# Reordering the opening of an attention and feed-forward kernel, and moving one group's final result to another engine

## The edit

In VectorE's list the statistics of chunk 4 move from behind `maxima(1)` to behind `max_rows(0)`, and those of chunk 5, which lay around `max_rows(0)`, all behind it; `set_up_root` moves ahead. GpSimd takes the roots for the input statistics and the second batch norm earlier, and the product with `bn2` and the three scaled diagonals pass from VectorE to it (`scale_diagonals`). TensorE's and ScalarE's lists are put in another order to go with that. ScalarE scales the fold row in unit (3, 9) instead of (3, 7). Group 2's result passes from TensorE and VectorE to GpSimd, group 0's starts before the last group's root, and the stores are 7 instead of 9.

```diff
...
 assert sum(PRODUCTS_AHEAD) + sum(PRODUCTS_AT) == (NG - 1) * TPC * TERMS
-DOWN_AFTER, Z_COPY_AFTER, Z_TURN_AT, LAST_TURN_AT = 6, 15, (19, 31), (6, 8, 10)
-RESULT_AT = (43, 44, 49)
+DOWN_AFTER, Z_COPY_AFTER, Z_TURN_AT, LAST_TURN_AT = 6, 15, (19, 31, 44), (6, 8, 10)
+RESULT_AT = ()
...
 WP_SCALED_AT, WP_HIGH_AT, WP_LOW_AT = (1, 10), (1, 13), (2, 10)
-FC_HIGH_AT, FC_LOW_AT, FOLD_AT, FOLD_SCALE_AT = (2, 14), (3, 4), (3, 5), (3, 7)
+FC_HIGH_AT, FC_LOW_AT, FOLD_AT, FOLD_SCALE_AT = (2, 14), (3, 4), (3, 5), (3, 9)
...
-RESULTS_POOL = 2
+RESULTS_POOL = 3
...
 set_dve = sem("set_dve")
 set_pe = sem("set_pe")
 set_pool = sem("set_pool")
+scale_step = sem("scale_step")
 bn_var_ready = sem("bn_var_ready")
 w1_ready = sem("w1_ready")
 tau_ready = sem("tau_ready")
...
 sp.wait_ge(out_pool, TPC)
 store(0, TPC)
-sp.wait_ge(out_dve, TPC // 2)
+sp.wait_ge(out_pool, 2 * TPC)
+store(TPC, TPC)
+sp.wait_ge(out_dve, 1)
+store((NG - 1) * TPC, 1)
+sp.wait_ge(out_pool, 2 * TPC + TPC // 2)
 store(2 * TPC, TPC // 2)
-sp.wait_ge(out_pool, TPC + TPC // 2)
-store(TPC, TPC // 2)
-sp.wait_ge(out_pool, 2 * TPC)
-store(TPC + TPC // 2, TPC // 2)
+sp.wait_ge(out_dve, 2)
+store((NG - 1) * TPC + 1, 1)
 sp.wait_ge(out_dve, TPC)
+store((NG - 1) * TPC + 2, TPC // 2)
+sp.wait_ge(out_pool, 3 * TPC)
 store(2 * TPC + TPC // 2, TPC // 2)
-for t in range(TPC):
-  sp.wait_ge(out_dve, TPC + t + 1)
-  store((NG - 1) * TPC + t, 1)
-sp.wait_ge(stored, 16 * (5 + TPC))
+sp.wait_ge(stored, 16 * 7)
 @block.tensor
 def _(pe):
...
 def set_up_scales():
+  pe.wait_ge(scale_step, 1 + KT)
   pe.wait_ge(tau_ready, 1)
   pe.wait_ge(qkv_scaled, NCH - 1)
   for k in range(KT):
...
   first_maxima(0, 2, 2)
   first_maxima(1, 0, TPC)
   turn_stacks(2)
+  first_maxima(2, 0, 2)
   qkv_products(4)
-  first_maxima(2, 0, 2)
   turn_stacks(3)
   first_maxima(2, 2, 2)
   first_maxima(3, 0, 2)
   qkv_products(5)
   first_maxima(3, 2, 2)
-  qkv_products(6)
   max_rows(0)
-  turn_stacks(4)
   early_scores(0)
   early_scores(1)
   early_values(0)
   early_values(1)
-  first_maxima(4, 0, 2)
   early_values(2)
   early_values(3)
+  early_values(4)
+  turn_stacks(4)
+  qkv_products(6)
+  early_values(5)
+  first_maxima(4, 0, 2)
+  early_values(6)
   turn_stacks(5)
   qkv_products(7)
-  early_values(4)
+  early_values(7)
   first_maxima(4, 2, 2)
-  early_values(5)
+  early_values(8)
   first_maxima(5, 0, 2)
-  early_values(6)
+  early_values(9)
   first_maxima(5, 2, 2)
-  early_values(7)
+  early_values(10)
   turn_stacks(6)
-  early_values(8)
   first_maxima(6, 0, 2)
-  early_values(9)
+  set_up_scales()
+  early_values(11)
+  first_maxima(6, 2, 2)
   turn_stacks(7)
-  set_up_scales()
-  first_maxima(6, 2, 2)
-  early_values(10)
+  early_values(12)
   first_maxima(7, 0, 2)
-  early_values(11)
-  early_values(12)
+  early_values(13)
   first_maxima(7, 2, 2)
   pe.wait_ge(v_lo, NCH)
-  early_values(13)
   early_values(14)
   max_rows(1)
   scores(0)
...
 stack_q(3)
 high_v(3)
 copy_stacks(3)
-scale_qkv(4)
-high_v(4)
-stack_k(4)
-copy_stacks(4)
 early_exponentials(0)
 early_exponentials(1)
 early_exponentials(2)
+scale_qkv(4)
+high_v(4)
+early_exponentials(3)
+early_exponentials(4)
+stack_k(4)
+early_exponentials(5)
+copy_stacks(4)
 scale_qkv(5)
+early_exponentials(6)
 high_v(5)
-early_exponentials(3)
 stack_k(5)
-early_exponentials(4)
+early_exponentials(7)
 copy_stacks(5)
-early_exponentials(5)
+early_exponentials(8)
 scale_qkv(6)
 high_v(6)
-early_exponentials(6)
+early_exponentials(9)
 scale_qkv(7)
+early_exponentials(10)
+stack_k(6)
+early_exponentials(11)
+copy_stacks(6)
 high_v(7)
-early_exponentials(7)
-stack_k(6)
-early_exponentials(8)
-copy_stacks(6)
 stack_k(7)
-early_exponentials(9)
+early_exponentials(12)
 copy_stacks(7)
-early_exponentials(10)
 skip_tile(0, 0)
-early_exponentials(11)
+early_exponentials(13)
 skip_tile(0, 1)
-early_exponentials(12)
+early_exponentials(14)
 skip_tile(0, 2)
-early_exponentials(13)
+early_exponentials(15)
 skip_tile(0, 3)
-early_exponentials(14)
-early_exponentials(15)
 skip_high(0)
 for n in range(UNITS):
   unit(n)
...
           apply_absolute_value=True)
   v.tensor_reduce(tops[:, 1:2], raw_f, AX.X, ALU.max, apply_absolute_value=True)
   link(v.tensor_copy(tops[:, 3:4], sc[:, 3:4]))
+  v.wait_ge(scale_step, 1)
+  v.tensor_reduce(tops[:, 2:3], binv[:, 1:4], AX.X, ALU.max, apply_absolute_value=True)
   link(v.memset(tops[0:2 * QK, 3:4], 1.0 / SKIP_SCALE))
-  v.wait_ge(set_pool, 2)
-  link(v.tensor_tensor(binv[:, 1:4], binv[:, 1:4], bn2[:, 0, :], ALU.mult))
-  v.tensor_reduce(tops[:, 2:3], binv[:, 1:4], AX.X, ALU.max, apply_absolute_value=True)
-  for k in range(KT):
-    last = v.tensor_scalar(diag_bn[:, k, :], ident[:, :], binv[:, 1 + k:2 + k], None, ALU.mult)
-  link(last)
   v.sem_inc(tau_ready, 1)
 def set_up_tops():
...
 def copy_zt(q):
   v.wait_ge(zt_ready, q + 1)
+  if q >= 2:
+    v.wait_ge(spread_pool, (q - 1) * TPC)
   v.tensor_copy(ztok[:, q % 2, :, :].rearrange("p t a -> p (t a)"),
          ps[:, TURN_BANK, Z_AT:Z_AT + TPC * DR]).then_inc(zt_copied, 1)
...
       copy_zt(q - 2)
     split_u(q)
   copy_u(NG - 1)
+  copy_zt(NG - 2)
   for q in range(RESULTS_POOL, NG):
     results(q)
...
 stats(3)
 maxima(0)
 maxima(1)
-stats(4)
 maxima(2)
+set_up_root()
 maxima(3)
 max_parts(0)
-sums(5)
 max_rows(0)
-moments(5)
-input_variance(5)
-attention_variance(5)
-set_up_root()
+stats(4)
+stats(5)
 stats(6)
 stats(7)
 maxima(4)
+set_up_scales()
 maxima(5)
-set_up_scales()
 maxima(6)
 set_up_tops()
 maxima(7)
...
   g.tensor_tensor(xm_lo[:, tiles, PD:C], skip[:, :, :], xm_hi[:, tiles, PD:C],
           ALU.subtract).then_inc(skip_lo, 1)
+def scale_diagonals():
+  g.wait_ge(set_pool, 2)
+  g.tensor_tensor(binv[:, 1:4], binv[:, 1:4], bn2[:, 0, :], ALU.mult).then_inc(scale_step, 1)
+  g.wait_ge(scale_step, 1)
+  for k in range(KT):
+    g.tensor_scalar(diag_bn[:, k, :], ident[:, :], binv[:, 1 + k:2 + k], None, ALU.mult).then_inc(scale_step, 1)
 def shift_residual(q):
   g.wait_ge(shift_step, 1)
...
     g.wait_ge(out_pool, q * TPC)
   for t in range(TPC):
     g.tensor_tensor(spread[:, t, :].rearrange("p (a b) -> p a b", b=DB), p2_row[:, :].rearrange("p (a b) -> p a b", b=DB),
-            ztok[:, q, t, :].unsqueeze(2).to_broadcast([P, DR, DB]), ALU.mult).then_inc(spread_pool, 1)
+            ztok[:, q % 2, t, :].unsqueeze(2).to_broadcast([P, DR, DB]), ALU.mult).then_inc(spread_pool, 1)
   for t in range(TPC):
     g.wait_ge(spread_pool, q * TPC + t + 1)
     g.tensor_tensor(xtok[:, q, t, :], spread[:, t, :], xtok[:, q, t, :], ALU.add).then_inc(out_pool, 1)
...
 bias_qk(3)
 split_qk(3)
 low_v(2)
+rstd_input()
+low_v(3)
+skip_scales()
+g.wait_ge(bn_var_ready, 2)
+root(binv[:, 1:4], bvar[:, 1:4], expo[:, 0:3]).then_inc(set_pool, 1)
 rstd_a(4)
-low_v(3)
+scale_diagonals()
 bias_qk(4)
 split_qk(4)
+rstd_a(5)
 low_v(4)
-rstd_input()
-skip_scales()
-rstd_a(5)
-g.wait_ge(bn_var_ready, 2)
-root(binv[:, 1:4], bvar[:, 1:4], expo[:, 0:3]).then_inc(set_pool, 1)
 bias_qk(5)
 split_qk(5)
 rstd_a(6)
...
 rstd_c(0, 0)
 rstd_c(1, 1)
 rstd_c(2, 0)
+results(0)
 rstd_c(3, 1)
 g.wait_ge(u_split, NG * 4)
-results(0)
 results(1)
+results(2)
 # ---- launch: eight cores; each takes one image and, of its positions, the queries of one half ----
```

## The computation

```python
# x: (4, 384, 64, 64); _ln_c: layer norm over channels, _ln_t: over the last axis
def conv(x):                                   # x = _ln_c(input)
    x_attn, x_skip = x[:, :96], x[:, 96:]
    xn = layer_norm(x_attn) * ln_w + ln_b
    q, k, v = split(bn1(w_qkv @ xn))           # 16, 16, 96 channels
    attn = softmax(q.T @ k * 16 ** -0.5)       # 4096 x 4096 per image
    out = v @ attn.T
    return bn2(w_proj @ relu(concat(out, x_skip)))
x = x + conv(_ln_c(x))
t = tokens(x)                                  # (4, 4096, 384)
w_fc, w_proj = kron(c_fc_1, c_fc_2), kron(c_proj_1, c_proj_2)
t = t + gelu(_ln_t(t) @ w_fc.T) @ w_proj.T     # 384 -> 1536 -> 384
```

## Where the time went without the edit

| | |
|---|---|
| time, median of 3 runs | 266.02 us (265.64 to 266.37) |
| the profiled execution: its time | 266.34 us |
| its span on the slowest core | 264.5 us |
| TensorE matmul busy | 234.9 us (89%) |
| VectorE busy | 199.6 us (75%) |
| ScalarE busy | 189.9 us (72%) |
| GpSimd busy | 166.9 us (63%) |
| TensorE busy from 42 to 75 us into the span, by stretch | 15.90 of 16.00 (46 to 62), 11.91 of 13.00 (62 to 75) |
| TensorE's share of the chain that ended last | 73% |

### Its profile

One profiled execution on the slowest core, in us unless ns is written; L12 is line 12 of the kernel. 1 busy time (PEld: TensorE's weight loads), 2 busy tenths in 40 slices (PEclk: granted clock), 3 DMA queues, 4 the chain that ended last, 5 costly groups with the idle time before them and its releaser, 6 DMA issues.

```text
span 264.5 us, 5939 instructions; the slowest of 8 cores (261.3 to 264.5 us)
## 1 busy us (share of the span) xinstructions
PE 234.9 (89%) x2240; PEld 163.2 (62%) x2240; DVE 199.6 (75%) x543; ACT 189.9 (72%) x298; POOL 166.9 (63%) x140
## 2 busy tenths in 40 slices
PE   1449897999989999999999999997999999998891
PEld 0437454887846767777776787785789554543230
DVE  3779979958799889778888787874458898968141
ACT  2057862676888789989899898977955676758940
POOL 1156766664079789987989879896967010102990
PEclk9999999999999999999999999999999999999997
DMA  5999999000000000510003400016004300000057
GB/s 119 216 269 282 280 226 169 14 0 2 0 2 0 2 0 5 94 30 0 2 2 55 66 2 0 4 17 105 2 2 66 53 2 0 4 0 1 2 206 270
DMA packets 13710, 17.03 MB, mean 64 GB/s; under 512 B 3473, under 2 KB 12818, under 8 KB 13682
## 3 DMA queue, kind: packets, MB, share of 16 engines
q1 hardware_dynamic: 11424, 13.44, 20.3%
q0 software_dynamic: 2112, 3.15, 7.4%
q10 hardware_dynamic: 146, 0.07, 0.1%
HBM read 10.36 MB, written 3.15 MB: 51 GB/s over the span
## 4 chain that ended last, share of the span: by engine, by line
PE 73%; DVE 11%; DMA 5%; issue 3%; SPq 3%; ACT 3%; POOL 1%; DVEq 0%; ACTq 0%
PE ps L626 9%; PE ps L733 9%; PE ps L571 7%; PE ps L661 6%; PE ps L659 6%; PE ps L663 6%; PE ps L656 5%; DMA wide<-in_x 5%; PE ps L610 5%; PE ps L767 4%; PE ps L758 4%; PE ps L582 3%; DVE mxp L1311 2%; PE ps L791 2%; PE ps L544 2%
## 5 line engine op out<-in xcount | busy, mean ns | idle before, releaser
L1647 POOL TENSOR_TENSOR pool<-pool 128x1024 f16<-128x1024 f32 x46 | 99.7, 2192 | 17.2 <-ACT pool L1000 16.9
L1306 DVE TENSOR_REDUCE mxp<-ps 128x1 f32<-128x512 f32 x96 | 64.5, 690 | 11.3 <-PE ps L571 9.4
L1000 ACT ACTIVATE pool<-ps 128x1024 f32<-128x1024 f32 x56 | 56.9, 1034 | 1.3 <-PE ps L626 1.3
L996 ACT ACTIVATE pool<-ps 128x1024 f16<-128x1024 f32 x46 | 47.4, 1031 | 12.6 <-PE ps L626 12.5
L659 PE MATMUL ps<-vs,pool 128*128 128x97 f16 x368 | 52.8, 206 | 0.4 <-DVEq L1235 0.4
L661 PE MATMUL ps<-vs,pool 128*128 128x96 f16 x368 | 52.7, 207 | 0.0
L663 PE MATMUL ps<-vs,pool 128*128 128x97 f16 x368 | 52.6, 205 | 0.0
L1038 ACT ACTIVATE pool<-ps,gelu_scale 128x512 f32<-128x512 f32 x48 | 31.2, 692 | 13.0 <-PE ps L758 12.9
L661 PEld LDWEIGHTS ps<-vs,pool 128*128 128x128 f16 x368 | 35.8, 97 | 6.8
L659 PEld LDWEIGHTS ps<-vs,pool 128*128 128x128 f16 x368 | 35.6, 97 | 5.8 <-issue 0.9
L571 PE MATMUL ps<-ks,qs 96*128 96x512 bf16 x96 | 36.5, 382 | 0.9 <-DVE mxp L1306 0.8
(11 more groups left out here) (181 smaller groups left out, 452.2 us busy)
## 6 DMA issues: line engine op xcount, KB each, us to landing
xtok<-in_xtok SPq DMA_DIRECT2D x7, 768.0 KB, 14.2
xtok<-shift_row POOLq DMA_DIRECT2D x4, 768.0 KB, 6.7
wide<-in_x SPq DMA_DIRECT2D x8, 192.0 KB, 13.6
out<-xtok SPq DMA_DIRECT2D x4, 384.0 KB, 3.3
xtok<-in_xtok SPq DMA_DIRECT2D x4, 192.0 KB, 4.5
out<-xtok SPq DMA_DIRECT2D x1, 768.0 KB, 4.1
out<-xtok SPq DMA_DIRECT2D x4, 192.0 KB, 3.1
wp_raw<-in_w_proj_t SPq DMA_DIRECT2D x1, 576.0 KB, 9.0
```

Of the source, the lines that this page charges most:

```text
L996: act.activation(p_hi[:, i % RING, :].rearrange("p (h n) -> p h n", h=KPU), scores, ACT.Exp, scale=SCALE).then_inc(high_act, 1)
L1000: act.activation(p32[:, i % RING, :].rearrange("p (h n) -> p h n", h=KPU), scores, ACT.Exp, scale=SCALE).then_inc(exp_done, 1)
L1306: v.tensor_reduce(mxp[:, t, c:c + 1], ps[:, MAX_BANKS[n % 2], :], AX.X, ALU.max).then_inc(mx_free, 1)
L1647: g.tensor_tensor(p_lo[:, i % RING, :], p32[:, i % RING, :], p_hi[:, i % RING, :], ALU.subtract).then_inc(low_pool, 1)
```

## Expected

It took the middle as bound by TensorE with the others in step, so an opening shift counts one for one. +2.2 - 1.5 - 1.8 = -1.1 gave 264.9 us, 262.0 to 267.2 in 8 of 10 cases.

## On the chip

Slower: a run takes 1.6% more time than it did.

| | before | changed |
|---|---|---|
| time, median of 4 runs | 265.83 us (265.58 to 266.37) | 270.19 us (269.23 to 270.75) |
| ratio, 95% interval | 1 | 1.0157 (1.0124 to 1.0191) |
| profiled execution: time, span of the slowest core | 266.34, 264.5 us | 270.27, 268.5 us |
| TensorE matmul / VectorE / ScalarE / GpSimd busy | 234.9 / 199.6 / 189.9 / 166.9 us | 233.9 / 200.1 / 189.5 / 176.9 us |

What follows compares the result with a forecast made beforehand.

Steps and rivals of the forecast that it cites:

- the slower way that the prediction named: Opening: key preparation, exponentials and reductions wait for one another, losing 4.5 us, giving 267.2 us; chance of any slower result 0.26.
- An earlier start of the first value tiles: Opening: the shift row's copy, no longer behind chunk 5's statistics, starts about 1.6 us before 44.24.
- An opening longer by 2.2 us in sum: Opening: second shift rows, at 72.40 us before, come 1 to 3 us later through new waits; taken as +2.2.
- The fold row scaled two units later: Middle: VectorE's largest value is there two units later, sparing the wait of ScalarE and then TensorE; -1.5 us.
- The end: Stores: one or two left instead of a queue, and TensorE drops four result products for one turning; -1.8 us.

## Looking back

### Why the prediction was wrong

The prediction said 264.9 us, faster by 1.1 us; the changed kernel takes 270.19 us where the kernel before takes 265.83, slower by 4.4 us. It also lies above the slower way that the prediction named, an opening that loses 4.5 us and ends at 267.2. By its terms:

- **An earlier start of the first value tiles, 1.6 us: right.** From the first shift rows' transposes to the first early score 2.5 us became 0.9 to 1.1 us on every core.
- **An opening longer by 2.2 us in sum: this is the step that failed.** The mechanism, engines that wait for one another in the new order, was named rightly; its size was not. Between the transposes of the first and the second shift rows 28.5 to 30.2 us became 34.2 to 34.9, so the loss is about 4.2 us on most cores. What the estimate lacked is how the waits follow on each other. TensorE turns chunk 4 (transposes its stacked keys) behind five value tiles, and ScalarE scales chunk 5 behind that turning, so chunk 5 can be turned only 5 us after chunk 4. TensorE has two value tiles to cover this and waits 1.15 us. VectorE then starts 2.0 us of reductions for the weight scales in front of chunk 5's maxima, and TensorE waits 1.35 and 0.22 us for VectorE, 0.69 us for chunk 6's keys, and 1.05 us in front of the second shift rows. With only VectorE's weight scales moved behind chunk 5's maxima the kernel took 268.64 us. With chunk 4's statistics and the opening lists of TensorE and ScalarE put back it took 266.26 us, and with both together 263.6 us.
- **TensorE's clock: not in the sum at all, a second miss.** In the changed kernel the granted clock fell to 0.62 to 0.82 between 75 and 80 us on all 8 cores and to 0.50, the 1.2 GHz level, until past 85 us on two of them; before, it was 1.00 there on all. The stretch behind the second shift rows takes 130.9 us at a granted clock of 1.00 (with the opening put back, on all cores), 132.3 to 132.5 us on six cores of the changed kernel and 134.6 us on two, whose spans of 268.5 and 268.3 us are the longest. The clock so costs 1.4 to 3.7 us. Filling the waits around the second shift rows with products that nothing reads kept the clock there and brought that stretch to 130.9 us on all cores, but the time stayed at 271.2 us: in its profile the clock of two cores fell at the earlier wait for VectorE, and the opening took them 37.1 and 38.5 us where the others took 34.2 to 34.8. The waits do not decide it alone: with the weight scales moved later, all cores had the same last two waits, of 1.05 and 0.51 us, and only four of the eight lost the clock. The Trainium skill, TensorE: Matmul & The Clock Gate, section A second HAM failure mode: psum-queue depth-cycling, says of another kernel that TensorE idles shortly and often between groups of matmuls there, and that its clock goes back and forth between the two levels. This case's trace agrees, with waits of 0.22 to 1.35 us in front of the fall at 75 us.
- **The fold row scaled two units later, 1.5 us: right, and too small.** ScalarE no longer stands idle until VectorE has its largest value. With the opening put back, so that the middle differs from the kernel before in this alone, that stretch fell from 132.95 us (seven of eight cores) to 130.93 us (all), by 2.0 us. In the changed kernel itself the clock hid it. ScalarE's scale of the fold row on core 3, before and then changed, where it has no wait in front:

```profile
180.19 0.62 ACT L1029 ACTIVATE fold<-fold,sc 128x384 f32<-128x384 f32 x1 [2.96 <-DVEq L1259]
```

```profile
186.05 0.62 ACT L1032 ACTIVATE fold<-fold,sc 128x384 f32<-128x384 f32 x1
```

- **The end, 1.8 us: right in direction, half its size.** From the last down product's copy to the end 9.4 to 9.8 us became 8.3 to 8.6, about 1.2 us. The feed-forward stretch in front of it grew from 49.7 to 50.0 us, although four result products left TensorE for one turning, so 0.9 us remain. What grew is the part between the third and the last turning of the feed-forward input: 10.2 us became 10.9 on all eight cores, and TensorE now waits 0.6 us for VectorE in front of the last one. Group 0's result on GpSimd, moved ahead, runs just then, and beside it VectorE's instructions take longer. On core 3, before (a cast of the split for the third group, the next fold, the last turning) and then changed:

```profile
230.84 0.22 DVE L1461 CAST us<-uf 128x128 f16<-128x128 f32 x1
...
235.79 0.60 DVE L1439 SCALAR_TENSOR_TENSOR wide<-xtok,cmv,fold 128x384 f32<-128x384 f32 x1
...
244.08 0.42 PE L745 MATMUL ps<-ident_h,us 128*96 128x128 f16 x4
```

```profile
233.47 3.29 POOL L1636 TENSOR_TENSOR pool<-p_row,ztok 128x384 f32<-128x384 f32 x4 [0.27 <-DVE ztok L1475]
234.32 0.88 DVE L1460 CAST us<-uf 128x128 f16<-128x128 f32 x1
...
238.71 1.34 DVE L1438 SCALAR_TENSOR_TENSOR wide<-xtok,cmv,fold 128x384 f32<-128x384 f32 x1
...
247.75 0.42 PE L748 MATMUL ps<-ident_h,us 128*96 128x128 f16 x4 [0.59 <-DVE us L1462]
```

  The two casts took 0.77 and 0.88 us instead of 0.23 and 0.22, the difference behind them 0.94 instead of 0.28, and the fold 1.34 instead of 0.60. The Trainium skill, SBUF — State Buffer, section Who interferes with whom, says that a VectorE instruction with two SBUF inputs contends with a GpSimd instruction that reads SBUF; the fold and the difference agree. The casts have one input and grew as well. That GpSimd's work is the cause is argued from the times alone, as no run here moved it by itself.

The two gains came to 2.9 us in these stretches where 3.3 had been forecast. That is partly luck, as one was larger and the other smaller than forecast.

**The main cause of the measured time** is the new order of the opening: with the whole opening put back and everything else kept, the kernel took 263.46 us, ratio 0.9898 (0.9871 to 0.9926), where the changed one has 1.0157. So the opening, with the clock that falls behind its waits, costs 6.7 us (270.19 - 263.46), and the later fold scale and the new end, alone, gain 2.4 us (265.83 - 263.46). With the terms as measured by stretch the sum is 265.8 + 4.2 + 1.4 to 3.7 - 2.0 - 0.9 = 268.5 to 270.8 us, around the 270.2 measured. Without the clock it is 267.1 us, close to the 267.2 of the slower way that the prediction named, so what lies beyond that is the clock. The late statistics of chunk 4 alone are not the cause: with them alone put back the kernel took 270.99 us. The diagonals that GpSimd took over cost nothing that shows: with them kept, and chunk 4's statistics, the two lists and the place of the weight scales as described above, it took 263.6 us. How the loss divides between the late statistics and the two lists stays open, as no run put the lists back and left the statistics late.

### What to carry to other kernels

When independent work is moved out of the way of a critical step, follow the whole loop of engines that it feeds (turn, copy, scale, split, stack, turn) and count how much work of TensorE is left to cover each lap; moving one engine's part back alone may show nothing. Waits of a microsecond on a TensorE that is otherwise busy can cost more than their length, because the clock may fall behind them, on some cores and not on others, and the time of the kernel is that of the slowest core: with chunk 4's statistics and the opening lists put back, a wait of 1.35 us was followed by such a fall on seven of eight cores, which took 31.8 to 33.5 us from the first to the second shift rows where the eighth took 30.3. A change of several independent parts should be timed part by part: here two gained 2.4 us together and the third lost 6.7 us.

### What the runs showed of the hardware that was not expected

- The clock fell at different waits on different cores of one execution under the same program: with TensorE's waits around the second shift rows filled, to 0.52 and 0.51 between 65 and 70 us on cores 2 and 7, and on none of the other six there.
- Between 40 and 50 us in the kernel before, the granted clock read 1.00 on core 3, yet eight products took 1.86 us which took 1.03 us from 53 us on. On core 0, where the reading was 0.50 to 0.52, the same products took 1.86 us at 44 us, and 1.03 us once it was 1.00. So the duration of a known product is a check on the reading of the clock. Core 3, before:

```profile
48.56 1.86 PE L610 MATMUL ps<-vq,pool 128*128 128x97 f32 x8
...
53.13 1.03 PE L610 MATMUL ps<-vq,pool 128*128 128x97 f32 x8
```

- One of the diagonals, 128x128 in f32 times a column, took GpSimd 0.59 us (three in 1.78 us, in the changed kernel) where VectorE took 0.22 us (three in 0.67 us).
